# Negated maxima in doubled column tiles, half turns in the first self attention, and a new order of steps

### Which function is being tuned?

```python
# layer 0, on all 512 tokens
q = ln(x); x = x + mha(q, q)                    # 16 heads of 8 channels
x = x + mha(ln(x), ln(context))
x = x + top2_experts(ln(x))
# layer 1, on the core's own 128 tokens (the keys are all 512)
x = ln1(x + causal_mha(x, x))
x = ln2(x + mha(x, context))
x = ln3(x + top2_experts(x))
```

### What does the change do?

Four things are changed.

1. The reduction that finds a maximum writes it negated, and at once into its column of `m_cols`. The step mcols is gone for attentions 0, 1 and 3. In attention 2, where an item's keys come in two halves, the maxima go to `m_half` and one minimum of the two halves is all that is left of mcols. The second, remaining part of a maximum is no longer written.
2. `m_cols` exists twice and items alternate. POOL clears both at the start.
3. In attention 0 the 16 maxima of an item are taken by head group (all of group 0, then all of group 1), and mt comes in two halves of one group each. The first four units of an item wait only for the first half.
4. `ORDER` is written anew. `mT_hi` and `mT_lo` now lie in the memory of `k_st0`.

```diff
-COUNTED = ("max", "unit", "av", "fc1", "fc2", "wsplit", "wload")
+COUNTED = ("max", "mt", "unit", "av", "fc1", "fc2", "wsplit", "wload")
...
-    qproj 0 1 1; max 0 0 1 *6; max 0 0 0 *16; max 0 0 1; mcols 0 0 0; max 0 0 1; mt 0 0 0; max 0 1 0 *2; unit 0 0 0;
...
+    max 0 0 0; vproj 0; max 0 0 0 *8; mt 0 0 0; max 0 0 0 *2; unit 0 0 0; max 0 0 1; max 0 0 0; max 0 0 1;
...
-        mT_hi = sb("mT_hi", [128, S], f32r)
-        mT_lo = sb("mT_lo", [128, S], f32r)
...
+        mT_hi, mT_lo = k_st[0][:, 0, :], k_st[0][:, 1, :]
...
-        m_raw = [sb(f"m_raw{i}", [128, HT, 2, GH]) for i in range(2)]
-        m_cols = sb("m_cols", [128, HT, 2, 128], f32r)
+        m_half = [sb(f"m_half{i}", [128, HALVES, 2, GH]) for i in range(2)]
+        m_cols = [sb(f"m_cols{i}", [128, HT, 2, 128], f32r) for i in range(2)]
...
                 elif s[0] == "mt":
-                    a, h, gp = s[1:]
+                    a, h, gp, part = s[1:]
                     nt = q_tiles(a)
-                    pe.wait_ge(mcols_ready, ORD[("mcols",) + s[1:]] + 1)
-                    for g in range(2):
+                    if a == 2:
+                        pe.wait_ge(mcols_ready, ORD[("mcols",) + s[1:4]] + 1)
+                    else:
+                        wait_done(pe, ("max", a, h, gp, 2 * GH * (part + 1) - 1 if a == 0 else n_max(a) - 1))
+                    for i, g in enumerate([part] if a == 0 else [0, 1]):
...
-                    if u == 0:
-                        wait_done(pe, ("mt", a, h, gp))
+                    if u == 0 or (a == 0 and u == n_units(0) // 2):
+                        wait_done(pe, ("mt", a, h, gp, 0 if u == 0 else 1))
...
-                    if m == 0 and i >= 2:
-                        dve.wait_ge(mcols_ready, ORD[("mcols",) + ITEMS[i - 2]] + 1)
-                    if is_self(a):
-                        t, g, j = m // (2 * GH), m // GH % 2, m % GH
-                        dve.tensor_reduce(m_raw[i % 2][:, t, g, j:j + 1], bank[:, 0:S if a == 0 else S // HALVES], AX.X,
-                                          ALU.max).then_inc(bank_done, 1)
+                    if m == 0:
+                        dve.wait_ge(pads_ready, 1)
+                        if i >= 2:
+                            wait_written(dve, ("mt",) + ITEMS[i - 2] + (n_mt(ITEMS[i - 2][0]) - 1,))
+                    heads = m_cols[i % 2][:, :, :, :].rearrange("p t g (j c) -> p t g j c", c=R)[:, :, :, :, HR]
+                    if a == 0:
+                        g, t, j = m // (2 * GH), m // GH % 2, m % GH
+                        dve.tensor_reduce(heads[:, t, g, j:j + 1], bank[:, :], AX.X, ALU.max,
+                                          negate=True).then_inc(bank_done, 1)
...
                 elif s[0] == "mcols":
...
-                    link(dve.tensor_scalar(hi, raw, -1.0, None, ALU.mult))
-                    dve.scalar_tensor_tensor(lo, raw, -1.0, hi.bitcast(f32), ALU.mult,
-                                             ALU.subtract).then_inc(mcols_ready, 1)
+                    dve.tensor_tensor(heads, both[0], both[1], ALU.min).then_inc(mcols_ready, 1)
```

More of the change, by code:

```diff
@@ L74, in n_units, with n_mt @@
     return {0: 8, 1: 2, 2: 4, 3: 2}[a]
+def n_mt(a):
+    return 2 if a == 0 else 1
 def n_av(a):
@@ new lines @@
+    max 0 1 0; mt 0 1 1; oev 0 0 1; unit 0 1 0 *2; otr 0 0 1; mt 0 1 0; av 0 1 0; aturn 0 0; max 0 1 1; unit 0 1 0;
+    wsplit; max 0 1 1; oproj 0 0; max 0 1 1; unit 0 1 0; max 0 1 1; norma caq 0; resid 1 0; normb caq 0; max 0 1 1;
+    normc caq 0; unit 0 1 0; av 0 1 0; unit 0 1 0; unit 0 1 1; av 0 1 0 *2; max 0 1 1 *2; oev 0 1 0; unit 0 1 1;
+    turn caq 0; max 0 1 1; unit 0 1 1; cvproj 0; unit 0 1 1; mt 0 1 1; qproj 1 0 1; otr 0 1 0; unit 0 1 1;
+    qproj 1 0 0; unit 0 1 1; av 0 1 1 *2; unit 0 1 1; max 1 0 1; max 1 0 0; unit 0 1 1; av 0 1 1; max 1 0 1;
@@ new lines @@
+    max 1 0 0 *2; av 0 1 1; max 1 0 1; oev 0 1 1; max 1 0 0; otr 0 1 1; max 1 0 1; mt 1 0 0; aturn 0 1; mt 1 0 1;
+    oproj 0 1; norma caq 1; normb caq 1; unit 1 0 0 *2; unit 1 0 1; normc caq 1; unit 1 0 1; av 1 0 0; oev 1 0 0;
+    turn caq 1; otr 1 0 0; qproj 1 1 0; qproj 1 1 1; av 1 0 1; max 1 1 0; oev 1 0 1; otr 1 0 1; max 1 1 0 *2;
+    aturn 1 0; qzero; max 1 1 0; max 1 1 1 *2; wsplit; max 1 1 1; mt 1 1 0; oproj 1 0; max 1 1 1; unit 1 1 0;
+    norma moe 0; mt 1 1 1; normb moe 0; normc moe 0; unit 1 1 0; unit 1 1 1 *2; resid 1 1; av 1 1 0; wsplit *2;
@@ new lines @@
+    oev 1 1 0; turn moe 0; av 1 1 1; otr 1 1 0; oev 1 1 1; otr 1 1 1; fc1 0 0; wsplit; aturn 1 1; route 0 0;
+    fc1 0 0; rgate 0 0; fc2 0 0; oproj 1 1; norma moe 1; fc1 0 0; normb moe 1; watt 2; fc1 0 0; fc2 0 0; fc1 0 0;
+    gturn 0 0; fc1 0 0; fc2 0 0; fc1 0 0; normc moe 1; turn moe 1; fc1 0 0; gbias 0 0; fc2 0 0; fc1 0 1; fc2 0 0;
+    route 0 1; fc2 0 0 *2; rgate 0 1; fc2 0 0; fc1 0 1; turn x1 0; fc1 0 1; fc2 0 1; kproj 2 0 0; wload;
+    qproj 2 0 0; kproj 2 1 0; fc1 0 1; watt 3; fc2 0 1 *2; qproj 2 0 1; fc1 0 1; max 2 0 0; fc2 0 1; gturn 0 1;
@@ new lines @@
+    ckproj 1; av 2 0 1; wload; av 2 0 1; oev 2 0 1; otr 2 0 1; aturn 2 0; oproj 2 0; norma ln1; normb ln1;
+    normc ln1; turn ln1; qproj 3 0 1; qproj 3 0 0; max 3 0 1 *2; max 3 0 0 *2; mt 3 0 1; mt 3 0 0; unit 3 0 1 *2;
+    cvproj 1; unit 3 0 0 *2; av 3 0 1; oev 3 0 1; av 3 0 0; oev 3 0 0; resid 3 0; otr 3 0 1; otr 3 0 0; aturn 3 0;
+    oproj 3 0; norma ln2; normb ln2; normc ln2; turn ln2; route 1 0; resid 4 0; rsoft 1 0; fc1 1 0 *4; rgate 1 0;
+    fc2 1 0; fc1 1 0 *2; fc2 1 0 *3; fc1 1 0; gturn 1 0; fc2 1 0; fc1 1 0; fc2 1 0; gbias 1 0; fc2 1 0 *2;
@@ L126 @@
+    norma ln3; normb ln3; final
 """
@@ L141 @@
 PLAN = plan()
+ITEMS = [s[1:4] for s in PLAN if s[0] == "av" and s[4] == 0]
+ITEM = {it: i for i, it in enumerate(ITEMS)}
 def numbered(*kinds):
```

89 lines of the change are left out of this document (35 added, 54 removed).

### Where does the old version spend its time?

One profiled execution on the slowest core, in us unless ns is written; L12 is line 12 of the kernel. 1 busy time (PEld: TensorE's weight loads), 2 busy tenths in 40 slices (PEclk: granted clock), 3 DMA queues, 4 the chain that ended last, 5 costly groups with the idle time before them and its releaser, 6 DMA issues. The chain is left out here.

```text
span 263.3 us, 4677 instructions; the slowest of 8 cores (257.9 to 263.3 us)
## 1 busy us (share of the span) xinstructions
PE 221.4 (84%) x1691; PEld 178.0 (68%) x1691; DVE 160.6 (61%) x520; ACT 137.1 (52%) x249; POOL 37.7 (14%) x63
## 2 busy tenths in 40 slices
...
GB/s 146 273 61 125 197 157 174 146 2 1 2 0 2 2 33 69 0 2 1 102 0 4 80 159 74 230 20 80 1 2 0 2 0 0 0 0 5 0 0 10
DMA packets 7390, 14.26 MB, mean 54 GB/s; under 512 B 883, under 2 KB 1736, under 8 KB 7368
## 3 DMA queue, kind: packets, MB, share of 16 engines
...
HBM read 12.86 MB, written 0.07 MB: 49 GB/s over the span
## 5 line engine op out<-in xcount | busy, mean ns | idle before, releaser
L520 ACT ACTIVATE P<-ps_sc 128x1024 f32<-128x1024 f32 (+2 forms) x46 | 43.6, 986 | 36.8 <-PE ps_sc L697 36.5
L936 DVE TENSOR_REDUCE m_raw<-ps_ring 128x1 f32<-128x512 f32 (+1 forms) x96 | 52.3, 594 | 6.3 <-PE ps_ring L635 3.4
L530 ACT ACTIVATE P<-ps_sc,cols 128x256 f32<-128x256 f32 (+1 forms) x96 | 33.6, 448 | 24.0 <-PE ps_sc L799 20.6
L812 PE MATMUL ps_ring<-w,P 128*128 128x128 f32 x320 | 38.2, 275 | 0.0
L812 PEld LDWEIGHTS ps_ring<-w,P 128*128 128x128 f32 x320 | 36.9, 192 | 0.2
L635 PE MATMUL ps_ring<-k_m,q 128*128 128x512 f32 x64 | 28.6, 541 | 3.2 <-DMA k_m<-k_st 2.7
L1064 DVE SCALAR_TENSOR_TENSOR x<-ps_ring,comb,x 128x128 f32<-128x128 f32 x39 | 12.2, 347 | 28.9 <-PE ps_ring L812 27.3
L477 ACT ACTIVATE hi_part<-ps_ring,cols 128x256 fp32r<-128x256 f32 (+2 forms) x40 | 17.9, 523 | 19.5 <-PE ps_ring L595 9.8
L635 PEld LDWEIGHTS ps_ring<-k_m,q 128*128 128x128 f32 x64 | 13.4, 226 | 13.2 <-DVE m_raw L936 6.8
L727 PE MATMUL ps_o<-P,v_aug 128*32 128x256 f32 (+1 forms) x384 | 21.5, 349 | 0.2 <-ACT P L520 0.2
L697 PEld LDWEIGHTS ps_sc<-q,k_m 128*128 128x128 f32 x128 | 18.8, 196 | 3.8 <-ACT P L520 1.3
...
## 6 DMA issues: line engine op xcount, KB each, us to landing
...
```

The costliest lines, as they stand in the source:

```text
L520: act.activation(P[t % PRING][0:p, :, 0:w], ps_sc[t % 2][0:p, :, 0:w], ACT.Exp, scale=float(HD) ** -0.5, **hidden_keys).then_inc(wide_done, 1)
L530: ins = act.activation(dst, src, ACT.Gelu, bias=col(COL_B1 + (L * E + e) * NC + c))
L812: ins = pe.matmul(bank[:, i * 128:(i + 1) * 128], hidden(P[t % PRING], L, c)[:, i * 128:(i + 1) * 128], w, start=c == 0, stop=c == NC - 1)
L936: dve.tensor_reduce(m_raw[i % 2][:, t, g, j:j + 1], bank[:, 0:S if a == 0 else S // HALVES], AX.X, ALU.max).then_inc(bank_done, 1)
```

### How fast was the old version?

| what | value |
|---|---|
| median of 3 runs | 264.2 us (264.12 to 265.61) |
| the profiled execution | 265.4 us, span of its slowest core (core 3) 263.3 us |
| granted TensorE clock, mean of that core | 0.890 of full speed |
| PE busy | 221.4 us (84%), 1691 instructions |
| DVE busy | 160.6 us (61%), 520 instructions |
| ACT busy | 137.1 us (52%), 249 instructions |
| POOL busy | 37.7 us (14%), 63 instructions |

### What was predicted before the run?

No single bound: DVE, then PE in the first self attention, PE in layer 0's experts, waits in the second cross attention. Terms sum to -9.15 us, profiled 265.4 to 256.2, from the median 264.2 to 255.1; 80% range 250.5 to 261.5.

### Faster or slower?

Run time went down by 3.3%.

The changed kernel takes **255.4 us** (median of 4 runs, 254.85 to 256.86) against 264.2 for the kernel before; the ratio is 0.967 (0.963 to 0.971). The forecast was 255.1 within 250.5 to 261.5. The profiled execution took 256.9 us, 8.5 less than that of before.

The account below looks back on a forecast made before the run.

Parts of the forecast that it names:

- First reduction at 25.4: Start of the first self attention: ACT paces the same projections, so the first reduction stays at 25.4 us.
- First self attention, -4.3: First unit 7.9 us earlier with 12 maxima ahead; 14 more maxima behind it cost 3.6; last av 4.3 earlier.
- wsplit, +2.6: Second query half's norm: POOL's splits of experts 5 and 6 hold DVE's small steps, 6.2 us instead of 3.6.
- my upper end of 3.8: The bad end for that norm: no small step gets in between POOL's instructions, norm 7.4 us, +3.8.
- mcols, -1.1 and 0.7: Removed mcols pairs, 0.36 us each: three in the first cross attention save 1.1, two in the second 0.7.
- Experts of layer 0, +0.8: PE is full there, and nine maxima of the second self attention stand there instead of six: 0.8 us longer.
- Second self attention, -3.6: DVE-bound start: bias addition and three reductions go ahead, less waiting, mcols and copies: 3.6 us shorter.
- Second cross attention, -2.5: Both items go through each step together; mt come 0.6 us apart, minus some lost overlap: 2.5 us shorter.
- Experts of layer 1, -1.05: Four fc1 instead of two ahead of rgate, so PE no longer waits for the fifth fc1: 1.05 us shorter.
- the splits don't hit the norm: Rival: split loads land later or the norm's steps slip in between; without the 2.6, 252.5 us; chance 0.18.
- The gain of the first attention: Rival: first self attention's 4.3 us is eaten as maxima alternate with units and PE waits for DVE; 259.4; chance 0.20.
- The lower clock: Rival: PE stays at the lower clock behind the first unit; 274.6 us if it lasts until 73.3; chance 0.08.

Follow-up runs that it names:

- the run with 16 ahead: The changed kernel with all 16 maxima of the first item and both half turns ahead of its first unit: 258.3 us, ratio 0.977.
- the run with 26: The changed kernel with 26 maxima ahead of the first unit of the first self attention, later maxima moved forward by fourteen places: 262.4 us, ratio 0.992.
- the two runs: Changed kernel, last four wsplit directly behind the first four: 251.9 us. Kernel before, two wsplit behind the second half's resid, loads issued early: ratio 1.017, 4.5 us slower.
- the run with three moved: The changed kernel with all splits early and three second self attention maxima moved from the last expert to behind the key projections: 252.2 us, ratio 0.954.
- the run without it: The changed kernel with the old list for the experts of layer 1, two fc1 ahead of rgate: 256.6 us, ratio 0.971.
- the kernel before with two late splits: The kernel before with the splits of its last two experts moved behind the resid of the second query half: ratio 0.999, no change.

### Why the prediction came out where it did

The time was right to 0.3 us, and part of that is luck. The terms missed by up to 1 us in opposite directions, and DVE's work ends 8.3 earlier on core 3 and only 7.0 in the medians over the cores, where the sum says 9.15.

- **First reduction at 25.4.** It came 0.7 earlier in the medians (1.25 on core 3). "They are the same" was wrong: half a key projection stands behind the first maximum now, so two copies of ACT and two instructions of DVE no longer stand ahead of it. I charged them behind and did not take them off ahead; putting them back moved the reduction by 0.5. The size is uncertain: its medians run from 22.6 to 24.6 in the nine kernels with the new list up to there, and from 24.4 to 24.8 in the three with the old one.
- **First self attention, -4.3.** Measured -4.1 (-5.0 on core 3), by two misses that cancel: 0.7 is the earlier start, and from the first reduction on the last av is only 3.4 earlier. The part ahead of the first unit held, 9.1 us where my rows gave 9.0. Behind it the stretch is 4.2 longer (medians), not 3.6. A maximum taken out of it gave back 0.25 in the run with 16 ahead, as I had it, and 0.14 in the run with 26. Between its first unit and the end of its last av that run has the same 38 maxima, 32 units and 16 av as the kernel before and takes 2.2 longer; the lower clock, which lasts 3.9 us there against 2.4, is 0.8 of that at most. The depth alone is worth nearly 7; why the rest of the new list gives back 2.5 of it (3.5 from the first reduction on) was not tried, and stays open.
- **wsplit, +2.6.** The mechanism and the 6.2 us held, step for step: six small steps were done when POOL was (96.24), five and the normalized tile were left. The term was still too small: behind the wait of 2.68 PE's clock is at 0.50 to 0.55 over 5 us, and the way from the norm to the first fc1 takes another 1.5 to 2.3. By the two runs the place of these splits costs 3.5 to 4.5, beyond my upper end of 3.8 in one of them. Each held step ended within 0.03 us of POOL's instruction, and the 64 reductions of the changed kernel's first self attention, some of them beside splits, all took 677 to 694 ns. The Trainium skill (SBUF — State Buffer, "Who interferes with whom") says that the engine which comes first keeps the shared pair of ports for its whole instruction and the other is fully blocked, and that a reduction never contends on this chip; by both the trace agrees for DVE. That POOL was blocked by the two steps that ran free can't be seen: its two subtractions there took 1.29 and 1.26 us, and 1.27 to 1.32 in the kernel before.
- **mcols, -1.1 and 0.7.** Putting two such instructions back cost 1.5 and 0.8 by stage: somewhat more than forecast.
- **Experts of layer 0, +0.8.** 1.3 in the medians. The three maxima make the 0.8 or less (0.45 by the run with three moved); PE's part of the bias addition now lies in this stage too, which I hadn't counted; that it is the rest was not tried.
- **Second self attention, -3.6.** -2.65. A reduction put ahead was worth 0.3 (0.9 for three), not 0.41; what else of the 1 us is missing was not tried.
- **Second cross attention, -2.5.** -3.3, with the mt at 0.73 from each other; I had left too little for the overlap of units and av.
- **Experts of layer 1, -1.05.** -0.5 as the difference of the medians, -1.6 on core 3; the stage itself is 1.1 shorter in the median, and the run without it gave 1.0.

Of the rivals, that the splits don't hit the norm did not come true, but it hung on little: they need not have, had their loads come later, as in the kernel before with two late splits. The gain of the first attention was not eaten. The lower clock did not stay behind the first unit (0.62 from 33.3 to 38.3, then 1.00), but it came back where I had not looked for it, behind the norm.
